# The scan's front moved one step earlier, products moved between steps 3 to 7, and VectorE's odd jobs of the attention moved behind its first Newton operation

**Profile.** The page is one execution under the profiler, slowest core; times in us unless marked ns, Lnnn a source line. Parts: engine busy times, 40 slices in busy tenths (PEclk is TensorE's granted clock), DMA queues, the critical chain, the costliest instruction groups (busy, mean ns, idle before and its releaser), DMA issues.

```text
span 479.1 us, 13169 instructions
## 1 busy us (share of the span) xinstructions
PE 400.3 (84%) x4306; PEld 308.8 (64%) x4306; DVE 318.8 (67%) x1547; ACT 242.6 (51%) x1202; POOL 192.3 (40%) x498
## 2 busy tenths in 40 slices
PE   5657878788989997989899999999999999887643
PEld 4456756666644456678678777777777778676432
DVE  4535565686422547677887888888888878786654
ACT  2613433333245564555666666666666666553434
POOL 3156656666500334425525524524524525524000
PEclk9979999999899996555555555555555555555555
DMA  7311111111100000000000000000000000000000
GB/s 208 81 24 25 20 18 20 22 18 21 18 0 1 0 1 3 1 2 3 2 0 3 1 2 14 2 2 12 0 0 11 0 0 12 3 2 11 2 0 33
DMA packets 26997, 7.16 MB, mean 15 GB/s; under 512 B 21208, under 2 KB 26272, under 8 KB 26944
## 3 DMA queue, kind: packets, MB, share of 16 engines
q1 hardware_dynamic: 26368, 6.29, 5.9%
q10 hardware_dynamic: 576, 0.21, 0.2%
HBM read 4.38 MB, written 2.10 MB: 14 GB/s over the span
## 4 chain that ended last, share of the span: by engine, by line
PE 42%; DVE 25%; POOL 11%; issue 9%; ACT 5%; SPq 5%; DMA 2%; POOLq 0%; DVEq 0%
PE psum L678 8%; PE psum L658 5%; PE psum L649 5%; PE psum L551 4%; POOL m L358 4%; DVE hg_hi L1383 3%; DVE hg_lo L1387 3%; PE psum L592 3%; POOL s_hist L361 3%; POOL s_w L364 3%; ACT add L948 2%; PE psum L581 2%; PE psum L760 2%; DVE hg L1385 2%; PE psum L659 2%
## 5 line engine op out<-in xcount | busy, mean ns | idle before, releaser
L928 ACT ACTIVATE g_r<-psum 128x16 f32<-128x16 f32 x128 | 23.7, 185 | 71.9 <-PE psum L659 71.0
L372 POOL TENSOR_TENSOR fac_a<-root,inv_a 128x64 f32<-128x64 f32 x16 | 5.1, 320 | 136.3 <-DVE inv_a L1292 136.3
L655 PE MATMUL psum<-hg_hi,w_lo 128*128 128x16 f16 x254 | 46.0, 188 | 8.7 <-DVE hg_hi L1383 8.6
L315 POOL TENSOR_TENSOR kbd<-kv,kmask 128x1024 f32<-128x1024 f32 x16 | 30.8, 1926 | 46.0 <-DMA v_c<-v_dram 30.0
L658 PE MATMUL psum<-hg_lo,w_lo 128*128 128x16 f16 x254 | 37.9, 183 | 12.4 <-DVE hg_lo L1387 5.8
L948 ACT ACTIVATE add<-psum 128x16 f32<-128x16 f32 x128 | 23.8, 186 | 44.5 <-PE psum L659 43.0
L655 PEld LDWEIGHTS psum<-hg_hi,w_lo 128*128 128x128 f16 x254 | 29.4, 116 | 25.3 <-DVE hg_hi L1383 23.7
L1383 DVE TENSOR_TENSOR_SCAN hg_hi<-keep,add 128x32 f16<-128x32 f32 x128 | 30.2, 236 | 21.8 <-ACT add L948 18.5
L937 ACT ACTIVATE h_rnn<-psum,b_rnn 128x16 f32<-128x16 f32 x128 | 35.8, 279 | 16.2 <-PE psum L659 16.1
L656 PE MATMUL psum<-hg_hi,w_hi 128*128 128x16 f16 x254 | 42.5, 174 | 0.0
L649 PE MATMUL psum<-x_all,w_gx 128*128 128x128 f32 (+1 forms) x96 | 36.2, 482 | 5.9 <-DVE x_all L1359 5.9
(11 more groups left out here) (216 smaller groups left out, 1408.3 us busy)
## 6 DMA issues: line engine op xcount, KB each, us to landing
v_c<-v_dram SPq DMA_DIRECT2D x128, 8.0 KB, 1.7
v_dram<-kv SPq DMA_DIRECT2D x16, 64.0 KB, 1.6
out_t<-x_all SPq DMA_DIRECT2D x8, 128.0 KB, 1.9
x_all<-in_x SPq DMA_DIRECT2D x3, 256.0 KB, 5.2
w_ff<-in_w_ff SPq DMA_DIRECT2D x1, 512.0 KB, 7.5
w_rec<-in_w_rec SPq DMA_DIRECT2D x1, 256.0 KB, 5.7
w_qkv<-in_w_qkv SPq DMA_DIRECT2D x1, 192.0 KB, 2.6
x_all<-in_x SPq DMA_DIRECT2D x1, 192.0 KB, 3.9
```

Source lines behind the costliest of these rows:

```text
L655: pe.matmul(ps, w_lo[:, w, :], hi, start=False, stop=False, skip_group_check=True)
```

**Starting point.**

| what | value |
|---|---|
| median of 3 runs | 480.75 us |
| the profiled execution: its own time, its span | 480.92 us, 479.1 us |
| TensorE busy, granted clock of the span | 400.3 us (84%), 0.676 |
| granted clock 50 to 110 us / from 200 us on | 1.00 / 0.50 |
| VectorE, ScalarE, GpSimd busy | 318.8, 242.6, 192.3 us |
| starts of the keys' expansion (kbd, L315), passes 2 to 15 | 27.92 to 122.42 us, 13 intervals |
| one tick, starts of the candidate's tanh (L948), j = 5, 6, 7, 0, 1, 2, 3, 4, 5 | 318.04, 320.13, 322.45, 324.57, 326.74, 328.83, 331.16, 333.64, 336.04 us |
| first and last start of the gate's sigmoid (L928), 128 steps | 180.5, 464.5 us |
| scan on GpSimd in one tick (L350 to last L361) | 305.00 to 313.12 us |

**Computes.**

```python
x = x + attn(x * softmax_b(cond . x), ...)            # 16 heads, within each position's block
x = x + ffn(element_logits(cond, x), ...)             # 8-bit fake-quantized weights + LoRA, gelu
# layer 1
h = tanh(xW_t + h @ Wh)                               # recurrence over t
Vinv = inv(V)                                         # complex 64 x 64
a, xc = gates(h)                                      # magnitudes, rsqrt, sigmoid of log
u = Vinv @ roll(xc);  s = scan(a, a * u)              # complex linear scan over t
x = x + real(V @ s + xc) @ w_out.T
Z, R = sigmoid(x Wz + H Whz), sigmoid(x Wr + H Whr)   # second recurrence over t
H = Z * H + (1 - Z) * tanh(x Wh + (R * H) Whh)
y = H @ Whq.T
x = x + small_ffn(y)                                  # 16 relu units per channel
```

**Change tried.** In the attention, VectorE's odd jobs move from behind the second Newton operation of a pass to between its first Newton operation and the attention's output scaling; some move by a pass. The conditioning sums move to an earlier place on TensorE and other banks. The values of chunk 0 go through DRAM by ScalarE's queue, not SyncE's. Newton runs 26 iterations with four scales, not 28 with two. In the ticks the scan's front on all engines moves about one step ahead, and the products change places.

```diff
-NEWTON_SCALED = 20
-NEWTONS = 28
-NEWTON_SCALE = 1.9
+NEWTON_SCALES = (1.9, 1.68, 1.3, 1.0)
+NEWTON_COUNTS = (20, 1, 1, 4)
+NEWTONS = sum(NEWTON_COUNTS)
...
# SyncE: chunk 0 is left to ScalarE
-            for c in range(NCH):
+            for c in range(1, NCH):
...
# ScalarE, ahead of the attention
             kv_parts(0, 0)
+            act.wait_ge(s_v, 1)
+            act.dma_start(v_dram[0], kv[:, 0, 1, :]).then_inc(s_vd0, 16)
             q_parts(0, 0)
             newton_ev(0)
             cond_exp(1)
             element_gelu()
+            act.wait_ge(s_vd0, 16)
+            v_blocks(act, 0, s_vc0)
...
# VectorE, attention
                 if front:
                     newton_d(n)
+                if c in GROUP_AT:
+                    cond_shift(GROUP_AT[c])
...
+                if c - 1 in GROUP_AT:
+                    cond_norm(GROUP_AT[c - 1])
+                if c + 1 in GROUP_AT:
+                    cond_prod(GROUP_AT[c + 1])
+                if c in (2, 5):
+                    weights_max(c // 5)
...
+                if 8 <= c < 13:
+                    weights_quant(c - 8)
+                if c in (NCH - 3, NCH - 2):
+                    weights_eff(c - NCH + 3)
                 if back:
                     attn_out(c - 1)
...
                 if front:
                     newton_d(n + 1)
-                if 8 <= c < 13:
-                    weights_quant(c - 8)
...
# TensorE, ticks: first places
                     if front and j == 0:
-                        scan_ax(odd, range(2))
-                    if front and j == 1:
-                        scan_ax(odd, range(6, 8))
+                        scan_ax(odd, range(4))
...
+                    # the second halves of inner_in and inner_out: j == 3, first place (were j == 2, second)
-                    if scan and j == 3:
...
-                        scan_y(par, 2)
                     if scan and j == 4:
-                        scan_y(par, 1)
-                    if scan and j == 5:
-                        gate_x(1, par, c2)
-                    if scan and j == 7:
 
                         for w in range(3):
                             bias(gate(w, par), w)
-                    if front and j == 6:
+                    if scan and j == 7:
+                        gate_x(2, par, c2)
+                    if front and j == 5:
...
# TensorE, ticks: second places
                     if front and j == 0:
-                        scan_ax(odd, range(2, 6))
+                        scan_ax(odd, range(4, 8))
...
+                    if scan and j == 2:
...
+                        scan_y(par, 2)
                     if scan and j == 3:
                         pe.wait_ge(s_red, CT * c2 + CT)
                         scan_y(par, 0)
                     if scan and j == 4:
+                        scan_y(par, 1)
+                    if scan and j == 5:
                         pe.wait_ge(x_1, c2 + 1)
                         gate_x(0, par, c2)
-                    if scan and j == 5:
-                        gate_x(2, par, c2)
+                    if scan and j == 6:
+                        gate_x(1, par, c2)
...
# ScalarE, ticks: square of the products j 1 -> 0, their copy 2 -> 0, squares of rsqrt 2,3,4 -> 1,2,3,
#   negation of xc 6 -> 5, roll 5 -> 4, copies of u 7 -> 6
-        RELU_AT = ({0: 3, 3: 4, 4: 5, 5: 6, 6: 7}, {4: 0, 5: 1, 6: 2})
+        RELU_AT = ({2: 3, 3: 4, 4: 5, 5: 6, 7: 7}, {4: 0, 5: 1, 7: 2})
# VectorE, ticks
-                    if front and j in (3, 6):
-                        a_inverse(c1, j // 6)
-                    if scan and j == 4:
+                    if front and j == 1:
+                        magnitude(c1)
+                        rsqrt_guess(c1)
+                    if front and j == 3:
+                        a_inverse(c1, 0)
+                    if scan and j == 5:
                         dve.wait_ge(y_mm, c2 + 1)
...
-                    if front and j in (2, 3, 4):
-                        rsqrt_u(c1, j - 2)
-                        rsqrt_y(c1, j - 2)
+                    if front and j in (1, 2, 3):
+                        rsqrt_u(c1, j - 1)
+                        rsqrt_y(c1, j - 1)
+                    if front and j == 4:
+                        scan_inputs(c1, odd)
                     if front and j == 5:
-                        scan_inputs(c1, odd)
+                        a_inverse(c1, 1)
```

More of the change, by code:

```diff
@@ L120, in build @@
         dd = sb("dd", [128, 128])
-        two_i = sb("two_i", [128, 2, 128])
+        two_i = sb("two_i", [128, len(NEWTON_SCALES), 128])
         exp_warm = sb("exp_warm", [128, 1])
@@ L217, in build, with v_blocks @@
             "y_pe", "y_cp", "i_mm", "i_cp", "q_re", "q_mm", "q_x", "o_mm", "g_acc", "stored"))
+        def v_blocks(queue, par, landed):
+            for e in range(8):
+                queue.dma_start(v_c[16 * e:16 * e + 16, par, :, :],
+                                v_dram[par][:, 16 * e:16 * e + 16].rearrange("(o k) x -> k o x", o=CT)).then_inc(landed, 16)
         block = ctx.enter_context(nc.Block())
@@ L249, in _ @@
                 sp.dma_start(dst, d[src]).then_inc(ld_l1, 16)
-            for c in range(NCH):
+            for c in range(1, NCH):
                 par = c % 2
                 sp.wait_ge(s_v, c + 1)
-                if c >= 2:
-                    sp.wait_ge(s_vc, 128 * (c - 1))
+                if c == 2:
+                    sp.wait_ge(s_vc0, 128)
+                if c >= 3:
+                    sp.wait_ge(s_vc, 128 * (c - 2))
                 sp.dma_start(v_dram[par], kv[:, par, 1, :]).then_inc(s_vd, 16)
-                sp.wait_ge(s_vd, 16 * (c + 1))
+                sp.wait_ge(s_vd, 16 * c)
                 if c >= 2:
                     sp.wait_ge(s_vbd, c - 1)
-                for e in range(8):
-                    sp.dma_start(v_c[16 * e:16 * e + 16, par, :, :],
-                                 v_dram[par][:, 16 * e:16 * e + 16].rearrange("(o k) x -> k o x", o=CT)).then_inc(s_vc, 16)
+                v_blocks(sp, par, s_vc)
             sp.wait_ge(split_b, 5)
@@ L320, in v_heads @@
             def v_heads(c, par):
-                pool.wait_ge(s_vc, 128 * (c + 1))
+                if c == 0:
+                    pool.wait_ge(s_vc0, 128)
+                else:
+                    pool.wait_ge(s_vc, 128 * c)
                 if c >= 2:
@@ L393, in cond_psum @@
         def cond_psum(g):
-            return bank[5 if g >= 2 else g][:, 0:GROUPS[g][1]]
+            return bank[min(g, 1)][:, 0:GROUPS[g][1]]
         def fc_psum(t, k):
@@ L418, in cond_sum @@
                 pe.wait_ge(c_prod, g + 1)
+                if g >= 2:
+                    pe.wait_ge(c_sub, g)
                 pe.matmul(cond_psum(g), ones[:, :], prod[:, first:first + n], start=True, stop=True).then_inc(c_sum, 1)
@@ L433, in weight_max @@
                 if step == 0:
-                    pe.wait_ge(w_max, 1)
+                    pe.wait_ge(w_max, 2)
                     pe.matmul(bank[0][0:2, 0:128], wmax[:, :], ident[:, :], start=True, stop=True).then_inc(w_row, 1)
@@ L525, in attention @@
                     qkv(c + 1, odd)
-                if c in (6, 7):
-                    weight_max(c - 6)
+                if c in (6, 8):
+                    weight_max(c // 8)
                 if c == 0:
                     element_logits(1)
+                if c in GROUP_AT:
+                    cond_sum(GROUP_AT[c])
                 if c in (NCH - 4, NCH - 3):
@@ L638, in bias @@
             def bias(ps, w):
-                pe.matmul(ps, b_6[:, w, :], ones_b[:, :], start=False, stop=False, skip_group_check=True)
+                pe.matmul(ps, b_6[:, w, :], ones_b[:, :], start=(w < 2), stop=False, skip_group_check=True)
             def rnn_in(k, par):
@@ L647, in gate_x @@
             def gate_x(w, par, c):
-                pe.matmul(gate(w, par), w_gx[:, w, :], x_all[:, bass.ds(c * CH, CH)], start=(w < 2),
+                pe.matmul(gate(w, par), w_gx[:, w, :], x_all[:, bass.ds(c * CH, CH)], start=False,
                           stop=False, skip_group_check=True)
@@ L739, in tick @@
                         inner_out(pair - 1, 0)
-                    if scan and j == 3:
[L741 to L744, removed]
-                        scan_y(par, 2)
+                    if ffn and par == 1 and j == 3:
+                        pe.wait_ge(y_cp, c4 + 1)
+                        inner_in(pair, 1)
+                    if ffn and par == 0 and j == 3 and not (isinstance(pair, int) and pair in (0, LAST)):
+                        inner_out(pair - 1, 1)
                     if scan and j == 4:
-                        scan_y(par, 1)
-                    if scan and j == 5:
-                        gate_x(1, par, c2)
-                    if scan and j == 7:
                         for w in range(3):
                             bias(gate(w, par), w)
-                    if front and j == 6:
+                    if scan and j == 7:
+                        gate_x(2, par, c2)
```

(83 more changed lines are left out.)

49 lines of the change are left out of this document (13 added, 36 removed).

**Predicted.** It took three stretches (start, attention passes, ticks) to be each bound by the order on one engine. 480.75 less 4 for the start, 9 for the attention and 5 for the ticks gave 462.75, say 463 us, in 455 to 472.

**Outcome.** The kernel now needs 2.9% less time.

| | before | after |
|---|---|---|
| median | 481.12 us (4 runs, 480.74 to 482.05) | 467.70 us (4 runs, 464.65 to 469.38) |
| ratio, 95% interval | | 0.9711, 0.9656 to 0.9766 |
| profiled execution: its own time, its span | 480.92, 479.1 us | 469.38, 467.6 us |

A forecast was written before the change was run, and what follows sets the result against it.

The forecast's parts named there:

- The ticks, 5 us forecast: In the recurrence's ticks: output products moved behind the candidate hide behind its tanh and TensorE's x_all wait goes, saving 5 us.
- 0.4 us in 13 ticks: The ticks' saving: 0.9 us in steps 3 to 5 less 0.5 us given back, over 13 ticks, 5 us.
- The three long steps: Tick steps j = 3, 4, 5, at 2.33, 2.48 and 2.40 us against 2.09 us for the cheapest, 0.9 us over.
- The price in steps 0, 1 and 7: In a tick, these steps take more into a first place or onto ScalarE and VectorE, giving back 0.5 us.
- A pass gets shorter, 8 us in 13 passes and 1 us for Newton: Attention: VectorE's odd job fills idle time, saving 0.6 us in each of 13 passes; two Newton iterations fewer save 1 us.
- stop the passes at 6.5 us: Attention: TensorE, busy 8.7 of 10 us at 80 to 90 us, keeps passes of 7.27 us from going below about 6.5.
- The odd job of 2.11 us: VectorE's job at an attention pass's end, claimed almost free once put into the 2.20 us idle ahead of output scaling.
- The start, 4 us forecast: At the kernel's start: chunk 0's values leave some 8 us earlier on ScalarE's queue, with 4 us counted as saved.
- ScalarE has nine issues to make in exchange: At the start, the price on ScalarE for sending chunk 0's values; of some 8 us, 4 us were counted saved.
- The clock as the way to slower: Denser attention drops the clock to 0.50 before 130 us, not at 180; some 23 us more, 486 us; slower 0.04.

**Why the prediction was right in its sum and wrong in two of its terms.**

The forecast was 463 us (455 to 472) and the kernel took 467.7 us. The main cause of the 13.4 us gained is the ticks' half. On the attention of before it alone took 472.4 us, beside 482.3 us for the kernel before: 9.9 us. The attention's half adds only 3.5 to 4.7 us. The sum came near partly by luck: the start was off by 6.6 us and a cost of 3.9 us was left out, while the passes gained 1.5 us and the ticks 2.8 us more than forecast.

In what follows, attn is VectorE's output scaling of the attention, once per chunk, and "the first attn" is that of chunk 0; the first and last tanh are those of the second recurrence's candidate; step 2-3 is the time from the candidate's tanh of step j = 2 to that of j = 3.

- **The ticks, 5 us forecast.** Right in mechanism, too small. The forecast was that an output product ahead of the candidate holds the candidate, and hides behind the tanh when it stands behind it. With only the two products of steps 3 and 4 put back ahead of the candidate, in exchange for smaller products (the second halves of the last network and the biases), the kernel took 473.1 us, 7.1 of the 7.8 us between the first and last tanh were lost, and the two steps went from 2.09 to 2.34 and 2.33 us. The mis-sized term is "0.4 us in 13 ticks". Over ten ticks in the middle a tick went from 17.95 to 17.35 us, 0.6 us, and each of the fifteen whole ticks of the second recurrence gained, by 0.2 to 0.8 us. The ticks ahead of the first tanh gained 1.5 us more where the ticks' half ran alone; in the whole change a stretch at half clock took that back. The three long steps gave 0.90 us, as forecast, and step 6-7 another 0.10 us. The price in steps 0, 1 and 7 was put at 0.5 us. It was 0.19 us there, and 0.21 us in step 5-6, which the forecast had not named.

- **A pass gets shorter, 8 us in 13 passes and 1 us for Newton.** Right in direction and near in size up to chunk 13: a pass took 6.50 us (84.50/13) against 7.31 us, 10.5 us in all. (The forecast's own figures, 7.27 and 6.5 us, give 0.77 us a pass, 10 us in 13 passes; it counted 0.6 us.) TensorE did not stop the passes at 6.5 us, as the shortest took 4.92 us. The reason given was half right. The odd job of 2.11 us was not 2.11 us of work. Behind attn it waited for GpSimd's expansion of the values, and ahead of attn it takes 0.68 us, while the wait moves to the next operation with two inputs in SBUF (qin, 0.28 to 1.48 us in the pass at 89 us). With all odd jobs put back, passes 0 to 13 took 90.3 us, 5.8 us more, of which about 2 us lie in one pass at half clock. The remaining 4.7 us came from the rest of the attention's changes, for which the forecast had 1 us. But the kernel with the jobs put back took 467.9 us, no more than with them moved: its first attn came 3.0 us sooner, the last two passes gave back 2.4 us less and the stretch behind them 1.6 us less. So in this kernel the move bought nothing in the end, as the Newton tables moved ahead of attn with the jobs and into GpSimd's expansions.

- **Left out: the values' way.** The forecast let TensorE stop the shorter passes near 6.5 us and did not look at SyncE. Its round of 6.0 to 6.6 us per chunk (a store, 1.6 us until it lands, eight loads in 3.9 to 4.9 us) binds when passes stay below it, as the last ones did (4.92 us from attn 12 to 13). From attn 13 to 15 it took 12.55 us against 8.62 us, 3.9 us given back. With half of the loads left out these passes took 8.62 us again and the kernel 461.4 us.

- **The start, 4 us forecast: the step that failed.** The first chunk's values left 8.8 us earlier, as forecast, and the first attn came 2.6 us later, not 4 us sooner. On the way the 8.8 us shrank: the store took 5.7 us to land and not 1.8 us, so the loads had landed 5.7 us sooner, and GpSimd had expanded the values 4.1 us sooner, as chunk 1's keys now stood ahead of them. Even these 4.1 us bought nothing, because TensorE's product with the values started at 28.27 us (27.98 us before). "ScalarE has nine issues to make in exchange" named the price, and the forecast still counted 4 of the 8 us as saved. Eight of them hold ScalarE for 3.8 us and push its copy for TensorE to 18.8 us and chunk 1's keys to 19.4 us, and TensorE then worked at half clock until 27 us. Behind that, three small Newton tables on VectorE met GpSimd's expansions and took 3.89 us. With chunk 0's values on SyncE's queue again the same tables took 0.49 us, the first attn came at 29.6 us and the kernel took 462.5 us. With ScalarE's queue kept and the tables made ahead of the attention the first attn came at 30.4 us, as in the kernel before, and the kernel took 463.2 us.

- **The clock as the way to slower.** It did not come. The granted clock fell to 0.50 for good at 181 us after and at 182 us before. In the kernel after it also fell for short stretches in the attention, at 34, 82 and 130 us, each behind a stretch in which TensorE had less to do, as these windows show for the first and the last (columns: window, its length, busy us and instructions of TensorE, its weight loads, VectorE, ScalarE and GpSimd, then granted clock, DMA share, GB/s):

```profile
30.00:32.00 2.00, 0.08 (x1) 0.00 (x0) 1.97 (x2) 0.00 (x0) 1.30 (x1) 1.00 0.17 18
32.00:34.00 2.00, 0.66 (x15) 0.49 (x23) 1.96 (x6) 0.29 (x2) 0.00 (x0) 1.00 0.12 13
34.00:36.00 2.00, 2.00 (x38) 1.62 (x29) 1.09 (x5) 1.27 (x3) 0.00 (x0) 0.55 0.00 0
...
124.00:128.00 4.00, 2.20 (x9) 0.85 (x7) 0.74 (x3) 3.21 (x6) 1.49 (x1) 1.00 0.04 5
128.00:132.00 4.00, 3.44 (x36) 2.21 (x37) 0.29 (x1) 0.00 (x0) 0.46 (x1) 0.72 0.00 0
```

  The full level is 2.4 GHz and 0.50 is 1.2 GHz. The pause at 30 to 34 us is the tables' stall, the one at 124 to 128 us the wait for the last values. In this trace each of the two waits was paid twice: the pass behind the first (attn 0 to 1) took 7.41 us, and the stretch behind the last (attn 15 to the first tanh) took 47.55 us. But the fall does not always follow. With half of the value loads left out from chunk 2 on, the same tables took the same 3.89 us and TensorE paused nearly as long (2.9 us against 3.3 us), yet the clock stayed full behind it:

```profile
30.00:32.00 2.00, 0.00 (x0) 0.00 (x0) 1.93 (x4) 0.00 (x0) 0.55 (x1) 1.00 0.08 8
...
34.00:36.00 2.00, 1.62 (x15) 1.43 (x14) 1.39 (x6) 1.77 (x9) 0.15 (x1) 1.00 0.00 0
```

  The pass took 5.88 us there. With chunk 0's values by SyncE the last two passes waited as long as in the kernel after (12.72 us), and the stretch behind them, at full clock, took 45.91 us. The Trainium skill, page TensorE: Matmul & The Clock Gate, Part 1, says that half the rate is the default state and that activity releases it. By that rule a shorter wait can give back more than itself; these traces agree where a fall comes, 1.5 us for the first and 1.6 us for the last. What decides whether it comes behind a given pause stays open, and so does how much of the 4.5 to 6.3 us that these kernels gained over the whole change is owed to fewer falls and how much to their edits.

**What to carry to other kernels.**

In a recurrence, sort the filler of a step by what stands behind it. Ahead of the product that the chain waits for, an output product of 1.1 us cost 0.24 to 0.25 us here; behind it, nothing. Before an odd job is moved by its measured length, see what another engine does meanwhile: a job of 2.1 us may be 0.7 us of work, and its wait can go to the next operation. When a stage gets shorter, add up the round of the queue that feeds it as well, and give small transfers to an engine only where nothing waits for that engine.

**What the runs showed of the hardware.**

VectorE stands still while GpSimd works from SBUF, but only in some of its operations. The plainest case is a 2x2 operation in the kernel after, on VectorE:

```profile
65.55 1.84 DVE L1021 TENSOR_SCALAR wdiag<-ident,wtop 2x2 f32<-2x2 f32 x1
```

and GpSimd beside it:

```profile
65.42 1.95 POOL L334 TENSOR_TENSOR vbd<-v_c,vmask 128x1024 f32<-128x1024 f32 x1
```

It took 0.22 us in the kernel before, where GpSimd was idle. In the same way qin, an operation with two inputs in SBUF, took 1.25 to 2.04 us instead of 0.28 us in seven of sixteen passes, while psumr (a reduction of one input in SBUF, 0.41 us) and pmax and pshift (inputs in PSUM, 0.42 and 0.38 us) kept their lengths beside GpSimd. The Trainium skill, page SBUF — State Buffer, section "SBUF: two separate sides", has the rule: VectorE and GpSimd share a port pair, it is an exclusive lock, taken by a GpSimd operation or by a VectorE operation in a two-port mode or with two inputs in SBUF, whichever starts first, and "the other fully blocks". The traces agree: the 1.84 us end with GpSimd's operation, and so do the 3.89 us of the tables. In the other direction, GpSimd's expansion of the keys took 2.41 us and not 1.93 us where a VectorE operation of 0.68 us had begun 0.06 us ahead of it.

A DMA issue cost ScalarE 0.47 us (eight from 14.97 to 18.72 us), as much as it costs SyncE (0.45 us, eight in 3.62 us); SyncE's eight took up to 4.93 us in the attention. A store of 64 KB landed 5.7 us after its issue at 9.23 us, beside the first loads, and 1.6 us after it late in the attention.
